# Moving 175 of the 800 count blocks from a stage of their own into the second message pass, and zeroing only the tail of each bucket

## Chip, cores and metric

The kernel runs on one core of one Trainium2 chip. The metric is the device time of one execution in microseconds. The core has TensorE (PE; its weight loads are listed as PEld), VectorE (DVE), ScalarE (ACT), GpSimd (POOL) and SyncE (SP), which in this kernel only issues transfers. Sixteen DMA engines carry the transfers.

## What is computed

A graph network over 12,500 nodes and 400,000 edges, which are sorted by `dst`. Layer 0 is an equivariant message layer of two passes over the edges, and layer 1 is three graph convolutions that reuse the same edges. What matters here, cut from the reference:

```python
w = relu(edge_attr @ w1 + b1) @ w2 + b2            # 320 weights for each edge
x = node_attr[dst]
msg = einsum("ei,eij->ej", x, wa) ...              # first pass
out = segment_sum(msg, src) / count                # by src, then a norm
s, v = s0[dst], v0[dst]                            # second pass: needs the first pass's nodes
msg = einsum("ei,eij->ej", s, wa) + einsum("eic,ec,eij->ej", v, sh1, wb)
node1 = segment_sum(msg, src) / count
# graph convolution: out[col] += norm * h[row], three times over the same edges
```

## The kernel before, in words

**Order of stages** (`build`, L2477 to L2549): `prepare`, `place_blocks`, `count_subs` (stage "blocks"), `place_edges` (stage "sort"), `node_products`, `send_count_pass` (first pass), `bucket_sums`, `mean_nodes`, `send_pass` (second pass), `bucket_sums`, then the norm and the three convolutions. Stages follow one another behind a barrier of all engines (`Scope.__exit__`, L131).

**Groups.** The edges are 625 groups of 640 (five tiles of 128). Both passes go over groups in rounds of five, and each group has one of five slots of every buffer (`group`, L103).

**Second pass** (`send_pass` with `second` true, L724). For each group, SP loads edge attributes, destinations, a window of node rows and unit vectors (L777 to L788). PE makes the hidden layer (L823), picks the node rows by a one-hot product (L828, L831), makes the 320 weights for each of five tiles (L844) and sums a degree row (L852). ACT evicts and makes the one-hot (L891 to L910). DVE multiplies the weights by the node rows (`multiply`, L1031), adds up (`add_up`, L1040), prepares the window (L961) and the dot products (L984, L988), copies the indices (L1019) and adds degrees (L973). POOL then issues five indirect transfers for each group (L808), which scatter the 640 messages to rows of a table in HBM, sorted by the bucket of `src`. DVE's `add_up(0)` waits until the transfers of the same slot, five groups earlier, have landed (L1038). The five weight tiles lie in five banks of PSUM, guarded in two lots (L842).

**The table** has 100 buckets of 4480 rows of 32 numbers. Rows that no message reaches must be zero, since `bucket_sums` reads all 4480.

**Counting.** The three convolutions use a dense count matrix. It is counted in 800 blocks of 500 edges; each block takes on DVE a one-hot (`pair_parts`) and four key one-hots (`pair_keys`), on PE eight products of 125x125 by 500 columns, on ACT one eviction, and for every five blocks a load of 30 KB and a store of 1250 KB. 625 blocks are counted inside the first pass, one beside each group (L1302, L1374, L1437, L1444). The other 175 are counted in the stage "blocks" (`count_subs`, L1502). In that stage POOL also zeroes the whole table with 20 transfers of 2800 KB (L1534).

**node_products** (L1094) computes, for all nodes, products that the first pass reads. PE, DVE and ACT fill a double-buffered stage, and SP stores two halves for each of 25 chunks. POOL has nothing to do there.

Of the kernel before, what the change touches and what calls it, by code (L numbers as in the profile page):

```python
# [6 lines left out]
BF16 = mybir.dt.bfloat16  # L7
I32 = mybir.dt.int32
# [8 lines left out]
N = 12500  # L17
E = 400000
P = 128
T = 5  # L20
# [41 lines left out]
SPAN, SPANS = 700, 20  # L62
# [3 lines left out]
HIDDEN = NGB // SUB - 35  # L66
# [657 lines left out]
def send_pass(nc, d, k, second):  # L724

    nin, nout = (NS + NV, NS) if second else (NS, NV + NS)
    table = d["between_terms"] if second else d["x_terms"]
    row = FT if second else NS
    width = ACC_F[second]
    at = 0 if second else NV  # L730
    one_at = at + FT
    msgw = at + width
    w1, b1, w2 = k["w1"][second], k["b1"][second], k["w2"][second]
    with Scope(nc, f"send{second}") as c:
        ea = c.sb("ea", [P, R, UP * P])
        unit = c.sb("unit", [P, R, T, NC])
        dst_q = c.sb("dst_q", [P, R, 2 * P], I32)
        win = c.sb("win", [P, R, 3 * row], BF16)
        win_q = c.sb("win_q", [P, R, 4, 3 * row], BF16)
        off_node = c.sb("off_node", [P, 2 * P])  # L740
        hot_t = c.sb("hot_t", [P, R, 2 * P], BF16)
        counts = c.sb("counts", [P, R])
        xrow = c.sb("xrow", [P, R, T, row])
        vdot = c.sb("vdot", [P, T, NV, NC])
        hT = c.sb("hT", [P, R, UP * P])
        prod = c.sb("prod", [P, T, nout, nin])
        msg = c.sb("msg", [P, R, T, msgw])
        off_key = c.sb("off_key", [P, T, NA])
        hot_b = c.sb("hot_b", [P, R, T, NA], BF16)
        place = c.sb("place", [P, T, NA])  # L750
        found = c.sb("found", [P, T])
        base = c.sb("base", [1, R, NA], F32R)
        over = c.sb("over", [1, NA])
        most = c.sb("most", [1, 1])
        idx = c.sb("idx", [P, R, T], I32)
        w_ps, h_ps, mix_ps, rank_ps = c.banks(T)

        loaded = [c.sem(f"loaded{i}") for i in range(R)]
        unit_in = [c.sem(f"unit_in{i}") for i in range(R)]
        landed = [c.sem(f"landed{i}") for i in range(R)]  # L760
        (preset, cleared, off_ready, hot_ready, win_ready, deg_made, deg_added, h_made, h_ready, x_made, x_ready, w_made, w_used, sums, dots, x_full,
         msg_ready, key_off, key_hot, label_in, ranked, base_ready, placed, finds, idx_ready, idx_kept, refills, unit_refills, sent, dve) = (
            c.sem(x) for x in ("preset", "cleared", "off_ready", "hot_ready", "win_ready", "deg_made", "deg_added", "h_made", "h_ready", "x_made",
                               "x_ready", "w_made", "w_used", "sums", "dots", "x_full", "msg_ready", "key_off", "key_hot", "label_in", "ranked",
                               "base_ready", "placed", "finds", "idx_ready", "idx_kept", "refills", "unit_refills", "sent", "dve"))

        with nc.Block() as block:
            @block.sync
            def _(sp):
                def step(s, j):  # L770
                    g, slot, turn = group(s, j)
                    first = sp.value_load(k["base_i"][0:1, bass.ds(g, 1)], min_val=0, max_val=N - W)
                    at_least(sp, h_made, g - R + 1)
                    at_least(sp, x_made, g - R + 1)
                    sp.sem_inc(refills, 1)
                    one = bass.ds(g, 1)
                    sp.dma_start(ea[0:FE, slot, :], d["ea_t"][one].rearrange("o f e -> (o f) e")[:, 0:UP * P]).then_inc(loaded[slot], 16)  # L777
                    sp.dma_start(ea[LOW:LOW + FE, slot, 0:GE - UP * P], d["ea_t"][one].rearrange("o f e -> (o f) e")[:, UP * P:GE]
                                 ).then_inc(loaded[slot], 16)
                    sp.dma_start(dst_q[:, slot, 0:P], d["dst_rows"][one, 0:4, :].rearrange("o t e -> (o t) e")  # L780
                                 .unsqueeze(1).to_broadcast([4, W, P])).then_inc(loaded[slot], 16)
                    sp.dma_start(dst_q[0:W, slot, P:2 * P], d["dst_rows"][one, 4:5, :].rearrange("o t e -> (o t) e")
                                 .to_broadcast([W, P])).then_inc(loaded[slot], 16)
                    sp.dma_start(win[:, slot, :], table[bass.ds(first, W), :]
                                 .unsqueeze(0).to_broadcast([4, W, 3 * row])).then_inc(loaded[slot], 16)
                    at_least(sp, x_full if second else msg_ready, g - R + 1)
                    sp.sem_inc(unit_refills, 1)
                    sp.dma_start(unit[:, slot, :, :], d["units"][one].rearrange("o p c -> (o p) c")).then_inc(unit_in[slot], 16)  # L788
# [1814 lines left out]
```

## Time and profile before

| | us |
|---|---|
| three runs | 13207.81, 13208.76, 13227.2 |
| median | 13208.76 |
| profiled execution, its own time | 13216.3 |
| its span | 13214.6 |
| PE / DVE / POOL / ACT busy | 9589.0 / 8741.4 / 6207.1 / 3642.5 |
| mean granted TensorE clock | 0.73 |

The span is what the profile covers; the time of the execution is 1.7 us longer. Busy shares are means over stages with different limits, so each stage is read by itself: a view by stretches gives busy time, granted clock (1.00 is 2.4 GHz, 0.50 is 1.2 GHz) and the share of the DMA engines for each stage. Waits are idle times of an engine with what ended them; "issue" is idle time that no other engine or transfer ended.

### The profile page before, as it was taken

How to read it: one execution, taken by the hardware profiler on the slowest of the kernel's cores; microseconds unless marked ns; L12 is line 12 of the kernel's file. 1: busy time of each engine (PE TensorE's matmuls, PEld its weight loads, DVE VectorE, ACT ScalarE, POOL GpSimd, SP SyncE). 2: the span in 40 equal slices, each digit the busy share in tenths (PEclk: the TensorE clock that was granted, in tenths of full speed). 3: DMA queues.
4: the chain of work that ended last, by engine and by line, in shares of the span. 5: the costliest groups of instructions: out<-in, count | busy, mean ns of one | idle time of the engine just before them, and what ended most of it. 6: DMA issues, size and time to landing. Idle time of an engine off the chain costs nothing. (4 is left out here: it accounts for less than half of the span.)

```text
span 13214.6 us, 242294 instructions
## 1 busy us (share of the span) xinstructions
PE 9589.0 (73%) x53568; PEld 5553.1 (42%) x53568; DVE 8741.4 (66%) x19847; ACT 3642.5 (28%) x9707; POOL 6207.1 (47%) x6306
## 2 busy tenths in 40 slices
PE   2857777777777775558888888888844657998655
PEld 0334444444444444434444444444433334444423
DVE  5947999999999998977777777777778223111211
ACT  1425555555555552012222222222200000000000
POOL 1005777777777773047777777777720000000000
PEclk9957888888888886665555555555555777998776
DMA  5554333333333333311111111111133763553464
GB/s 207 196 149 106 102 97 97 97 97 100 97 97 97 99 98 101 111 52 43 43 44 43 43 44 44 43 44 44 43 99 135 303 271 125 196 195 117 190 262 175
DMA packets 1123552, 1502.68 MB, mean 114 GB/s; under 512 B 476785, under 2 KB 950106, under 8 KB 1069324
## 3 DMA queue, kind: packets, MB, share of 16 engines
q1 hardware_dynamic: 912710, 1365.28, 32.0%
q0 software_dynamic: 210560, 134.55, 3.9%
q14 instruction: 216, 1.77, 0.0%
q8 instruction: 66, 1.08, 0.0%
HBM read 1078.67 MB, written 420.20 MB: 113 GB/s over the span
## 5 line engine op out<-in xcount | busy, mean ns | idle before, releaser
L1264 POOL DMA_INDIRECT table<-send_msg,send_idx x3125 | 3091.6, 989 | 970.1 <-issue 909.6
L808 POOL DMA_INDIRECT table<-send_msg,send_idx x3125 | 2995.8, 959 | 973.5 <-issue 810.8
L844 PE MATMUL send_joined<-fc_w,send_hT 49*128 49x320 f32 x6250 | 2097.6, 733 | 2.9 <-issue 1.4
L1040 DVE TENSOR_REDUCE send_msg<-send_prod 128x32 f32<-128x640 f32 x1250 | 1228.6, 983 | 1090.3 <-DMA table<-send_msg,send_idx 1090.3
L1968 DVE TENSOR_TENSOR aggT<-aggT,dense_bank 128x20 f32 x2400 | 422.0, 176 | 2158.6 <-DVE aggT L1968 1517.7
L1952 PE MATMUL dense_bank<-dense_ring,terms 125*64 125x500 fp8e4 x9600 | 1194.9, 408 | 611.6 <-DVE aggT L1968 582.6
L1302 PE MATMUL send_joined<-send_hot_k,send_hot_p 125*125 125x500 bf16 x5000 | 1494.3, 453 | 50.4 <-DVE send_hot_k L1444 27.8
L844 PEld LDWEIGHTS send_joined<-fc_w,send_hT 49*128 49x128 f32 x6250 | 1099.3, 311 | 501.0 <-issue 438.9
L1444 DVE TENSOR_SCALAR send_hot_k<-iota_k,send_keys 125x1000 bf16<-125x1000 f16 x2500 | 1292.1, 559 | 0.0
L1031 DVE TENSOR_TENSOR send_prod<-send_joined,send_xrow 128x640 f32<-128x640 f32 x1250 | 1235.2, 988 | 40.2 <-PE send_joined L844 5.0
L1302 PEld LDWEIGHTS send_joined<-send_hot_k,send_hot_p 125*125 125x125 bf16 x5000 | 830.4, 167 | 763.0 <-issue 561.4
L891 ACT ACTIVATE send_hT<-send_bank,fc_b 128x384 f32<-128x384 f32 x625 | 363.1, 581 | 2780.4 <-PE send_bank L823 2780.3
L1952 PEld LDWEIGHTS dense_bank<-dense_ring,terms 125*64 125x64 bf16 x9600 | 632.6, 119 | 1166.0 <-issue 826.1
L823 PE MATMUL send_bank<-send_ea,fc_w 128*128 128x384 f32 x1250 | 942.9, 854 | 62.7 <-DMA send_win<-between_terms 58.8
L1349 ACT ACTIVATE send_off_key<-iota_b,key 128x100 f32<-128x100 f32 x3125 | 894.6, 361 | 24.3 <-POOL send_stage L1255 24.3
L1314 PE MATMUL send_bank<-send_base,ones_r 1*128 1x100 f32 x625 | 193.5, 310 | 939.7 <-issue 939.7
L1677 PE MATMUL bucket_bank<-bucket_planes,bucket_hot 128*128 128x96 bf16 (+1 forms) x7000 | 418.3, 236 | 574.5 <-DVE bucket_planes L1662 569.7
L1289 PE MATMUL send_joined<-send_prods,send_hT 49*128 49x160 f32 x6250 | 707.4, 329 | 0.0
L1947 PE MATMUL dense_bank<-dense_ring,terms 125*128 125x500 fp8e4 x3200 | 699.7, 375 | 8.9 <-DMA dense_ring<-counts 8.9
L1279 PE MATMUL send_bank<-send_ea,fc_w 128*128 128x384 f32 x1250 | 680.9, 633 | 32.8 <-DMA send_ea<-in_ea_t 32.8
L1458 DVE TENSOR_TENSOR send_prod<-send_joined,send_hot_w 128x320 f32<-128x320 f32 x1250 | 652.8, 562 | 74.2 <-PE send_joined L1289 73.3
L1467 DVE TENSOR_REDUCE send_msg<-send_prod 128x40 f32<-128x320 f32 x1250 | 701.5, 561 | 0.0
(297 smaller groups left out, 12111.6 us busy)
## 6 DMA issues: line engine op xcount, KB each, us to landing
dense_ring<-counts SPq DMA_DIRECT2D x384, 1562.5 KB
counts<-send_stage SPq DMA_DIRECT2D x125, 1250.0 KB
bucket_planes<-table SPq DMA_DIRECT2D x200, 560.0 KB
table<-send_msg,send_idx POOLq DMA_INDIRECT x6250
send_prods<-products SPq DMA_DIRECT2D x3125, 30.6 KB
send_ea<-in_ea_t SPq DMA_DIRECT2D x1250, 72.0 KB
send_ea<-in_ea_t SPq DMA_DIRECT2D x1250, 48.0 KB
table<-blocks_zeros POOLq DMA_DIRECT2D x20, 2800.0 KB
```

Of the source, the lines that this page charges most:

```text
L808: pool.indirect_dma_start(rows, bass.IndirectOffsetOnAxis(ap=idx[:, slot, t:t + 1], axis=0), msg[:, slot, t, at:msgw], None).then_inc(land ...
L823: nc.tensor.matmul(h_ps[:, 0:UP * P], w1[:, :], ea[:, slot, :], start=True, stop=True).then_inc(h_made, 1)
L844: nc.tensor.matmul(w_ps[:, t, 0:nin * nout], hT[own, slot, t // 2 * P:(t // 2 + 1) * P], w2[own, :], start=True, stop=True).then_inc(w_mad ...
L1031: nc.vector.tensor_tensor(prod[:, lot, :, :], w_ps[:, lot, 0:nin * nout].rearrange("p t (o i) -> p t o i", i=nin), xrow[:, slot, lot, 0:ni ...
L1040: nc.vector.tensor_reduce(msg[:, slot, LOTS[n], 0:nout], prod[:, LOTS[n], :, :], AX.X, ALU.add).then_inc(sums, 1)
L1264: pool.indirect_dma_start(rows, bass.IndirectOffsetOnAxis(ap=idx[:, slot, t:t + 1], axis=0), msg[:, slot, t, at:msgw], None).then_inc(land ...
L1289: nc.tensor.matmul(joined[:, (odd + j) % 2 * 2 + t % 2, t // 2 * wide:(t // 2 + 1) * wide], hT[own, slot, t // 2 * P:(t // 2 + 1) * P], pr ...
L1302: mm = nc.tensor.matmul(block_ps[:, half, :], hot_p[:, half_slot, t, 0:QA], hot_k[:, half_slot, t, half * HALF:(half + 1) * HALF], start=( ...
L1349: ins = nc.scalar.activation(off_key[:, t, :], k["iota_b"][:, :], ACT.Abs, bias=k["key"][:, bass.ds(g * T + t, 1)])
L1444: return nc.vector.tensor_scalar(hot_k[:, (odd + j) % 2, t, :], k["iota_k"][:, :], keys[0:QA, odd, col:col + 1], keys[0:QA, odd, SUB * TA ...
L1467: nc.vector.tensor_reduce(msg[:, slot, PARITIES[n], 0:nout], prod[:, PARITIES[n], :, :], AX.X, ALU.add).then_inc(sums, 1)
L1952: mm = nc.tensor.matmul(bank[i][side:side + SIDE, 0:CW], left, counts[0:NP, :, a, :], start=(node < 2 and layer != 1), stop=(node >= NA - ...
```

## The change

The stage "blocks" goes. Its 175 blocks are counted in rounds 0 to 34 of the second pass, one beside each of its first 175 groups. `send_pass` becomes `send_again_pass`. In the rounds that count, the weights have only four banks: tiles 0 to 3 wait until DVE has multiplied all of the group before, and tile 4 takes the bank of tile 0 once the first multiply of its own group has read it. The degree row goes through ACT into SBUF instead of being read from PSUM by DVE. POOL clears the count stage before the second pass's loads start. The table is no longer zeroed as a whole: in `node_products`, POOL zeroes rows 3584 to 4479 of each bucket in four transfers (100 buckets x 128 pieces of 896 bytes, 11.5 MB in place of 57.3 MB). If a bucket ends up with fewer than 3584 rows, `flag4` now sends the kernel to its slow general path, as an overfull bucket did before.

```diff
-SPAN, SPANS = 700, 20
+LEAST = 28 * P
+AGAIN = 35
+HIDDEN = NGB // SUB - AGAIN
@@ node_products: new block for POOL
+                nc.gpsimd.memset(zeros[:, :], 0.0).then_inc(cleared, 1)
+                pool.wait_ge(cleared, 1)
+                table = d["table"][0:NA * CAP, :].rearrange("(b r) f -> b (r f)", b=NA)[:, LEAST * ACC_F[0]:].rearrange("b (q n) -> q b n", q=P)
+                lots = 4
+                for i in range(lots):
+                    some = slice(i * NA // lots, (i + 1) * NA // lots)
+                    pool.dma_start(table[:, some, :], zeros[:, :].unsqueeze(1).to_broadcast([P, NA // lots, tail])).then_inc(zeroed, 16)
+                pool.wait_ge(zeroed, 16 * lots)
@@ end of send_count_pass
-                link(nc.vector.tensor_scalar(k["flag4"][:, :], most[:, :], float(MID), None, ALU.is_gt))
+                link(nc.vector.tensor_reduce(fewest[:, :], over[:, :], AX.X, ALU.min))
+                link(nc.vector.tensor_scalar(most[:, :], most[:, :], float(MID), None, ALU.is_gt))
+                link(nc.vector.tensor_scalar(fewest[:, :], fewest[:, :], float(LEAST - MID), None, ALU.is_lt))
+                link(nc.vector.tensor_tensor(k["flag4"][:, :], most[:, :], fewest[:, :], ALU.max))
@@ send_again_pass, POOL
+                nc.gpsimd.memset(ea[:, :, :], 0.0).then_inc(cleared, 1)
+                nc.gpsimd.memset(dst_q[:, :, :], -W - P).then_inc(cleared, 1)
+                pool.wait_ge(cleared, 2)
+                nc.gpsimd.memset(stage[96:P, :, :], 0.0).then_inc(cleared, 1)
@@ send_again_pass, PE
+                def weights(s, j, odd, tiles):
+                    g, slot, turn = group(s, j)
+                    for t in tiles:
+                        if t == 0:
+                            pe.wait_ge(h_ready, g + 1)
+                        if narrow(s, odd):
+                            if t == 0:
+                                at_least(pe, w_used, g * 2)
+                            if t == 4:
+                                pe.wait_ge(w_used, g * 2 + 1)
...
+                def step(s, j, half, odd):
+                    if counting(s, odd):
+                        weights(s, j, odd, range(4))
+                        count(s * R + j - 1, (odd + j + 1) % 2)
+                        weights(s, j, odd, (4,))
...
+                    front(s, j, 2)
@@ send_again_pass, ACT
+                    nc.scalar.activation(deg[0:1, slot, :], mix_ps[0:1, DEG:DEG + W], ACT.Copy)
...
+                def step(s, j, half, odd):
+                    if j >= 2 and counting(s, odd):
+                        evict(s, j - 2, half, odd)
...
@@ send_again_pass, DVE
+                    multiply(PARTS[0], True)
+                    window(s, j, 2)
+                    if counting(s, odd):
+                        multiply(PARTS[1], False)
+                        add_up(0)
+                        pair_parts(s, j, half, odd)
+                        pair_keys(s, j, odd, 0)
+                        pair_keys(s, j, odd, 1)
+                        multiply(PARTS[2], True)
+                        pair_keys(s, j, odd, 2)
+                        dot(s, j, 1, 0)
+                        add_up(1)
+                        pair_keys(s, j, odd, 3).then_inc(pair_ready, 1)
...
+                    dot(s, j, 1, 1)
+                    kept_rows(s, j)
+                    degrees(s, j)
@@ build
-        count_subs(nc, d, k, "blocks", HIDDEN, NGB // SUB - HIDDEN, True)
-                    send_pass(nc, d, k, 1)
+                    send_again_pass(nc, d, k)
```

## Rows read from the trace of the kernel before

**Rows 1.** Busy time by stretches: from:to, length, engines (busy, instructions), PE clock, DMA share, GB/s
```profile
225.90:681.30 455.40, 357.40 (x1400) 148.35 (x1400) 381.27 (x875) 177.53 (x175) 27.08 (x22) 0.93 0.60 227
236.00:390.00 154.00, 103.36 (x381) 48.40 (x382) 109.82 (x240) 47.68 (x47) 17.36 (x20) 0.84 0.99 376
767.00:787.00 20.00, 0.00 (x0) 0.00 (x0) 0.00 (x0) 0.00 (x0) 0.00 (x0) 0.50 0.83 98
787.00:1042.00 255.00, 214.97 (x2000) 118.10 (x2000) 82.84 (x125) 83.40 (x125) 0.00 (x0) 0.50 0.78 187
1082.00:5125.00 4043.00, 3036.53 (x16208) 1869.36 (x16206) 3665.79 (x9360) 2283.03 (x6219) 3090.39 (x3124) 0.86 0.36 98
5754.00:9700.00 3946.00, 3335.65 (x12456) 1788.20 (x12455) 2770.88 (x5611) 1062.09 (x3107) 2993.40 (x3123) 0.56 0.19 43
```

**Rows 2.** POOL's scatters by line: ns min/median/max, first and last start
```profile
L1264 POOL DMA_INDIRECT table<-send_msg,send_idx x3125: 954/958/1396, 1082.0 to 5125.6; - x196
L808 POOL DMA_INDIRECT table<-send_msg,send_idx x3125: 954/958/1116, 5753.6 to 9701.3; - x196
```

**Rows 3.** Waits in the second pass: who waited for what, us, times, longest
```profile
DVE send_msg L1040 <- DMA table<-send_msg,send_idx: 1090.3, 613, 2.4
```

**Rows 4.** Timeline at both ends of the stage "blocks": start, us, instruction
```profile
225.90 8.43 POOL L1527 MEMSET blocks_stage<- 32x10000 int16 x1 [71.61 <-POOLq L135]
...
681.36 0.34 SPq L669 DMA_DIRECT2D sort_src<-in_src_pos  x1
```

**Rows 5.** Waits in node_products
```profile
DVE products_stage L1117 <- DMA products<-products_stage: 99.5, 23, 6.1
```

**Rows 6.** Timeline of DVE in the second pass, one group
```profile
8004.03 0.82 DVE L1040 TENSOR_REDUCE send_msg<-send_prod 128x32 f32<-128x640 f32 x1 [1.52 <-DMA table<-send_msg,send_idx]
...
8006.37 0.82 DVE L1031 TENSOR_TENSOR send_prod<-send_joined,send_xrow 128x640 f32<-128x640 f32 x1
...
8007.35 1.15 DVE L1031 TENSOR_TENSOR send_prod<-send_joined,send_xrow 128x960 f32<-128x960 f32 x1
```

**Rows 7.** Timeline of DVE in the first pass, where it counts
```profile
3008.53 0.41 DVE L1437 TENSOR_TENSOR send_hot_p<-iota_q,send_keys 125x504 bf16<-125x504 f16 x1
3008.86 0.54 DVE L1444 TENSOR_SCALAR send_hot_k<-iota_k,send_keys 125x1000 bf16<-125x1000 f16 x1
...
3009.71 1.43 DVE L1444 TENSOR_SCALAR send_hot_k<-iota_k,send_keys 125x1000 bf16<-125x1000 f16 x3
3011.06 1.05 DVE L1458 TENSOR_TENSOR send_prod<-send_joined,send_hot_w 128x320 f32<-128x320 f32 x2
```

**Rows 8.** Timeline of PE in the second pass at 1.2 GHz, one group
```profile
8006.66 1.65 PE L823 MATMUL send_bank<-send_ea,fc_w 128*128 128x384 f32 x2
...
8008.10 0.49 PE L828 MATMUL send_bank<-send_win_q,send_hot_t 128*128 128x112 bf16 x3
...
8008.38 0.29 PE L831 MATMUL send_bank<-send_win,send_hot_t 128*128 128x28 bf16 x3
...
8008.60 3.56 PE L844 MATMUL send_joined<-fc_w,send_hT 49*128 49x320 f32 x10
```

**Rows 9.** Timeline of PE at the second pass's start, at 2.4 GHz
```profile
5776.29 0.22 PE L852 MATMUL send_bank<-fold,send_counts 128*1 128x32 f32 x2 [0.94 <-DVE aggT L973]
...
5777.66 2.06 PE L844 MATMUL send_joined<-fc_w,send_hT 49*128 49x320 f32 x10
5780.66 0.22 PE L852 MATMUL send_bank<-fold,send_counts 128*1 128x32 f32 x2 [0.94 <-DVE aggT L973]
```

**Rows 10.** PE's eight count products in the first pass, at 1.2 and at 2.4 GHz
```profile
3014.33 3.54 PE L1302 MATMUL send_joined<-send_hot_k,send_hot_p 125*125 125x500 bf16 x8
...
3020.09 1.86 PE L1302 MATMUL send_joined<-send_hot_k,send_hot_p 125*125 125x500 bf16 x8
```

**Rows 11.** Waits of DVE for PE in the first pass
```profile
DVE send_place L1415 <- PE send_bank L1316: 254.0, 428, 4.2
DVE send_prod L1458 <- PE send_joined L1289: 73.3, 80, 3.5
```

More of the change, by code:

```diff
@@ L1101, in node_products @@
         ps = c.banks(8)[0]
-        loaded, made, moved_v, moved_a = (c.sem(x) for x in ("loaded", "made", "moved_v", "moved_a"))
+        tail = (CAP - LEAST) * ACC_F[0] // P
+        zeros = c.sb("zeros", [P, tail])
+        loaded, made, moved_v, moved_a, cleared, zeroed = (c.sem(x) for x in ("loaded", "made", "moved_v", "moved_a", "cleared", "zeroed"))
         stored = [c.sem(f"stored{i}") for i in range(2)]
@@ L1134, in _ @@
                     sp.wait_ge(stored[i], 16 * 4 * ((chunks + 1 - i) // 2))
+            @block.gpsimd
+            def _(pool):
+                nc.gpsimd.memset(zeros[:, :], 0.0).then_inc(cleared, 1)
[6 more added lines that the diff above has]
+                pool.wait_ge(zeroed, 16 * lots)
             @block.tensor
@@ new lines, in _, with counting, narrow, over_both @@
+                link(nc.vector.tensor_tensor(k["flag4"][:, :], most[:, :], fewest[:, :], ALU.max))
+def counting(s, odd):
+    return odd is not None and (not isinstance(s, int) or s < AGAIN)
+def narrow(s, odd):
+    return odd is not None and (not isinstance(s, int) or s <= AGAIN)
+def over_both(eng, step):
+    for s in range(3):
+        for j in range(R):
+            step(s, j, s // 2, s % 2)
+    with eng.Fori(1, AGAIN // 2) as q:
+        for odd in (1, 0):
+            for j in range(R):
+                step(q * 2 + (2 - odd), j, q + (1 - odd), odd)
+    for s in range(AGAIN, AGAIN + 2):
+        for j in range(R):
+            step(s, j, s // 2, s % 2)
+    with eng.Fori(AGAIN + 2, ROUNDS - 1) as s:
+        for j in range(R):
+            step(s, j, None, None)
+    for j in range(R):
+        step(ROUNDS - 1, j, None, None)
@@ L1504, in count_subs @@
+def count_subs(nc, d, k, stage_name, first, n):
     with Scope(nc, stage_name) as c:
@@ L1508, in count_subs @@
         stage = c.sb("stage", [P, 2, SUB * WORDS], I16)
-        zeros = c.sb("zeros", [P, SPAN])
         ps = c.banks(8)[0]
-        cleared, zeroed, asked, hot_ready, made, evicted = (c.sem(x) for x in ("cleared", "zeroed", "asked", "hot_ready", "made", "evicted"))
+        cleared, asked, hot_ready, made, evicted = (c.sem(x) for x in ("cleared", "asked", "hot_ready", "made", "evicted"))
         keys_in = [c.sem(f"keys_in{i}") for i in range(2)]
@@ L1528, in _ @@
                 pool.wait_ge(cleared, 1)
-                if clear:
-                    nc.gpsimd.memset(zeros[:, :], 0.0).then_inc(cleared, 1)
-                    pool.wait_ge(cleared, 2)
-                    table = d["table"][0:NA * CAP, :].rearrange("(q r) f -> q (r f)", q=P).rearrange("q (n m s) -> n q m s", n=SPANS, s=SPAN)
-                    for i in range(SPANS):
-                        pool.dma_start(table[i], zeros[:, :].unsqueeze(1).to_broadcast([P, NA * CAP // P * ACC_F[0] // SPANS // SPAN, SPAN])).then_inc(zeroed, 16)
-                    pool.wait_ge(zeroed, 16 * SPANS)
             @block.vector
@@ L2493, in first_pass @@
                 else:
-                    count_subs(nc, d, k, "allblocks", 0, HIDDEN, False)
+                    count_subs(nc, d, k, "blocks", 0, HIDDEN)
                     no_sums(nc, k)
```

577 lines of the change are left out of this document (262 added, 315 removed).

## Prediction

> **What bounds the kernel now.** The stages run one behind the other, so I read the profile stage by stage: first busy time by stretches, then, for each stage that the change touches, the line or wait that fills it.
>
> The stage "blocks" lasts from 225.90 us, its first instruction, to 681.36 us, where the sort's first load is issued [rows 4]. That is 455.5 us in which DVE is busy for 381 and POOL for 27 [rows 1]. It is DVE's counting, and nothing else of the kernel runs beside it except the zeroing, which fills the DMA engines to 0.99 for its first 154 us at 376 GB/s [rows 1].
>
> The second pass is bound by POOL. Its 3125 scatters start between 5753.6 and 9701.3 us [rows 2]: 3947.7/3124 = 1.264 us for each, 6.32 us for a group of five. DVE's largest wait there, 1090.3 us, is for those transfers, in 613 of 625 groups [rows 3]. DVE could go faster: from the first `add_up` at 8004.03 to the multiply at 8006.37 are 2.34 us, from there to the second multiply 0.98, and that takes 1.15, so a group costs DVE 4.47 us and it idles 1.85 [rows 6]. At the start of the pass, before the slots are used up, PE's degree products at 5776.29 and 5780.66 stand 4.37 us apart [rows 9], which is the same rate. PE is busy for 3336 of 3946 us, yet mostly at 1.2 GHz (clock 0.56) [rows 1].
>
> The first pass already counts one block beside each group. Its scatters are (5125.6 - 1082.0)/3124 = 1.294 us apart, 6.47 us for a group [rows 2]: POOL's again, 0.15 us slower than in the second.
>
> **Part 1, the stage "blocks" goes: -455.5 us.** The sort's loads depend on nothing that the stage made, so its first load moves to where the stage's first instruction stood. The barrier and semaphore clearing lie inside the 455.5 [rows 4].
>
> **Part 2, the tails are zeroed in node_products: +20 us.** The bytes are 11.5 MB (100 buckets x 896 rows x 128 B). At 376 GB/s at a share of 0.99 [rows 1] they take 30 us of all DMA engines. They are issued at the stage's start, while the engines are at 0.83 with the loads on which the first product waits (20 us) [rows 1]; afterwards the stage runs at 0.78, and DVE waits 99.5 us in 23 of 25 chunks for the stores [rows 5]. So the stage is near its transfer limit: a transfer put in front of it is only partly hidden. Lower end 0 (255 us x 0.22 of idle engine time, 56 us, would hold it); upper end 35 (nothing hidden and small pieces a bit slower). I take 20, nearer the upper end, since all of it comes first and the loads share the engines with it. POOL is idle in this stage, so issuing costs nothing, and SP's queue gets nothing more.
>
> **Part 3, the second pass starts later: +8.4 us.** Its loads, PE and ACT now wait for a third memset, of the same shape as the one of 8.43 us [rows 4]. POOL does it alone behind the other two, and nothing covers it.
>
> **Part 4, 175 groups count.** DVE gets one `pair_parts` (start to next start 3008.53 to 3008.86, 0.33 us) and four `pair_keys` (three from 3009.71 to 3011.06, 0.45 each) [rows 7]: 2.13 us. The second multiply is cut in two, one more instruction, about 0.05. So DVE needs 4.47 + 2.13 + 0.05 = 6.65 us a group, which is more than POOL's 6.32 and also than the 6.47 that POOL needs beside counting. **DVE becomes the bound of these rounds.**
>
> PE has to keep up in a new order: weights 0 to 3, the count products, weight 4, the next front. At 2.4 GHz the group takes 4.37 - 0.94 = 3.43 us [rows 9] and the count products 1.86 [rows 10], 5.3 us. From the end of DVE's last multiply of the group before: weights 0 to 3 take about 1.65 (four fifths of 2.06), and the key one-hots for the count are ready after 0.45 + 0.13 + 1.06 + 0.45 = 2.1 us of DVE's work. The count ends at 4.0 and weight 4 at 4.4, which DVE needs only about 6.2 us after that point. So PE has 1.8 us in hand. At 1.2 GHz the same is 3.0 + 3.54 + 0.7 = 7.2 us [rows 8, 10], one too many. Both levels occur where the kernel counts today: the clock is 0.86 in the first pass against 0.56 in the second [rows 1]. I expect the counting rounds near the first pass's level, with DVE stalled now and then. The first pass bounds that: there DVE waited 254.0 + 73.3 us for PE, 0.52 us a group [rows 11]. Lower end 0, upper end 0.52; I take 0.15, because PE's slack here covers one slow stretch. Period 6.8 us.
>
> Extra: (6.80 - 6.32) x 175 = 84 us. SP gets 35 key loads and 35 stores of 1250 KB over some 1190 us: at 376 GB/s [rows 1] 3.4 us each, some 120 us of the engines in all, where their share is 0.19, and the loads run two groups ahead. SP also waits for evictions of the round before last, long done, with only later loads behind it. ACT gets one eviction (0.99 us in the first pass, 177.53/175 = 1.01 here [rows 1]) and one small copy for degrees, busy then for some 3 of 6.8 us. POOL's instructions do not change in number.
>
> **Part 5, the other 450 groups: 0.** Five banks again and the same five scatters at 1.264 us; POOL bounds them at 6.32 us, and DVE, PE and ACT have the idle time shown above. The degree row costs one ACT copy and saves PE its wait of 0.94 us for DVE [rows 9], neither of them on POOL's path.
>
> **Sum:** -455.5 + 20 + 8.4 + 84 = -343 us. The profiled execution took 13216.3 us and would take 12873; the median of the runs is 7.5 us lower, so I say **12866 us**. For this kernel about 0.2% (26 us) can be told from no change.
>
> **A rule against it.** In the first pass the scatters are 1.294 us apart and in the second 1.264 [rows 2], though DVE's key one-hots run in only one of the two; beside them POOL loses 0.03 us a scatter. The Trainium skill (SBUF — State Buffer, "Who interferes with whom") says that VectorE's `tensor_scalar` in a 2-port mode locks GpSimd out of a shared port pair for the whole instruction, and that descriptors cannot be written meanwhile. The trace shows little of that: by the rule in full, counting would have slowed the first pass far more.
>
> **Rivals.**
>
> *A, PE stays at 1.2 GHz in the counting rounds: slower than before.* The place is PE's queue. A group then takes 1.65 + 0.49 + 0.29 + 3.56 [rows 8] + 3.54 [rows 10] + 0.27 for degrees = 9.8 us, and (9.8 - 6.32) x 175 = 609 us, so -455.5 + 28 + 609 = +182: 13391 us. It decides from a period of 6.32 + 427/175 = 8.76 us. For it: the second pass is at 0.56 although PE is busy for 85% of it, and node_products is at 0.50 at 84% [rows 1]. Against it: in the stage "blocks" and in the first pass, with the same count products, it is 0.93 and 0.86. Chance 0.08, of which 0.02 ends within 0.2% of no change.
>
> *B, PE is at 1.2 GHz about half of the time and sets the pace:* (9.8 + 5.3)/2 = 7.55 us, +215, net -212: 12997 us. For it: four banks couple PE and DVE more tightly than before. Chance 0.15.
>
> *C, the lock.* If POOL lost the whole of the key one-hots, 4 x 0.45 us, its group would be 6.32 + 1.8 = 8.1 us: +315, net -112: 13097 us. That is what the page's rule would do here; against it stand the 0.03 us of the first pass. Chance 0.04.
>
> *D, POOL stays the bound*, because DVE's instructions pack better than I add them: 6.47 us, +26, zeroing hidden: -421, 12788 us. Chance 0.13.
>
> *E, the change does not do what it says:* a bucket has fewer than 3584 rows and the general path runs, at thousands of us more. The mean is 400,000/100 = 4000 rows for random sources. Chance 0.01.
>
> My forecast has the rest, 0.59.
>
> **Numbers.** Range 12785 to 13005: it takes in D and B and leaves out A, C and E, 0.13, plus some of B's far side. Faster by over 0.2%: forecast, B, C and D, 0.91. Within: 0.02. Slower: A's rest and E, 0.07.
>
> **What would show it.** Right: no stage before the sort; node_products longer by 10 to 30 us with the delay before its first product; the first 175 groups of the second pass at about 6.8 us with DVE busy nearly throughout and POOL waiting for DVE's indices; the rest at 6.32 us with the scatters 1.264 us apart; a clock of about 0.8 in the counting rounds. Wrong: PE busy throughout the counting rounds and DVE waiting for `joined` (A or B), scatters longer than 1.0 us beside the key one-hots (C), or POOL without a gap there (D).

## The result, and the profile after

Before 13208.28 us (median of 4 runs, 13205.55 to 13227.2), after **13044.92 us** (4 runs, 13039.22 to 13055.68): ratio 0.9876, 95% interval 0.9862 to 0.9889. The change makes the kernel faster by 163 us. I had said 12866, with a range up to 13005: the direction was right, the size was not, and 40 us of it lie outside the range.

I cut both spans at the scatters of the two passes, 13214.6 and 13047.7 us, -166.9 in all. The busy time by stretches of the kernel after answers to [rows 1]: the sort, node_products, the first pass, the counting rounds of the second pass, and its other rounds.

```profile
225.70:332.60 106.90, 0.03 (x4) 0.03 (x4) 60.11 (x43) 0.00 (x0) 7.45 (x9) 1.00 0.35 97
332.60:600.00 267.40, 214.94 (x2000) 118.00 (x2000) 82.81 (x125) 83.08 (x125) 0.00 (x0) 1.00 0.86 217
636.00:4757.00 4121.00, 2916.63 (x16212) 1756.02 (x16211) 3610.55 (x9364) 2320.68 (x6219) 3091.50 (x3124) 0.86 0.34 96
5396.00:6650.00 1254.00, 1048.31 (x4940) 543.16 (x4938) 1180.73 (x2640) 462.07 (x1237) 907.84 (x883) 0.88 0.27 75
6650.00:9490.00 2840.00, 2529.42 (x8912) 1265.99 (x8912) 1977.85 (x4020) 852.42 (x2667) 2156.78 (x2243) 0.51 0.18 43
```

The scatters of both passes, by line, answer to [rows 2]:

```profile
L923 POOL DMA_INDIRECT table<-send_msg,send_idx x3125: 957/962/1401, 636.4 to 4757.2; - x196
L1288 POOL DMA_INDIRECT table<-send_msg,send_idx x3125: 956/962/1219, 5395.6 to 9488.8; - x196
```

| Stretch | Before | After | Difference | Forecast |
|---|---|---|---|---|
| start to the sort's first load | 681.4 | 225.7 | -455.7 | -455.5 |
| from there to the first scatter | 400.7 | 410.7 | +10.1 | +20 |
| first pass | 4043.6 | 4120.8 | **+77.2** | 0 |
| between the passes | 628.0 | 638.4 | +10.4 | +8.4 |
| second pass, the groups that count now (175) | 1106.0 | 1244.8 | **+138.8** | +84 |
| second pass, the other groups | 2841.7 | 2848.5 | +6.8 | 0 |
| behind the last scatter | 3513.3 | 3558.9 | **+45.6** | 0 |

Two of the three large misses, the first pass and the stretch behind the last scatter, lie in loops that the change does not touch. In the first pass the waits have changed. Here they are in the kernel after (engine, line, waited for: us, times, longest):

```profile
ACT send_stage L1033 <- DMA counts<-send_stage: 965.2, 123, 11.2
...
PE send_joined L961 <- ACT send_stage L1033: 708.7, 115, 9.5
...
DVE send_prod L1117 <- PE send_joined L948: 468.9, 117, 7.5
```

In the kernel before, the last of these is the 73.3 us of [rows 11], and the first two are

```profile
ACT send_stage L1374 <- DMA counts<-send_stage: 32.0, 6, 7.2
...
PE send_joined L1302 <- ACT send_stage L1374: 19.5, 5, 5.8
```

So in the kernel after, ACT waits for the store of counts to land, PE for ACT, and DVE for PE. SP issues that store. SP's own timeline, across the end of one turn of its loop, says where: before,

```profile
3003.73 0.36 SPq L1239 DMA_DIRECT2D send_unit<-units  x1
3004.35 0.59 SPq L1213 DMA_DIRECT2D counts<-send_stage  x1
3005.66 0.37 SPq L1221 DMA_DIRECT2D send_keys<-block_keys  x1
```

and after:

```profile
3009.94 0.36 SPq L898 DMA_DIRECT2D send_unit<-units  x1
3010.55 0.60 SPq L872 DMA_DIRECT2D counts<-send_stage  x1
3015.80 0.36 SPq L880 DMA_DIRECT2D send_keys<-block_keys  x1
```

Between the store and the keys lies nothing but the loop's branch. From the branch to the next instruction SP takes 0.28 us (median of 61) before and 4.24 us after, 254 us in all against 17. The page's list of queues has a row that answers to this, the instruction packets (number, MB, share), first before and then after:

```profile
q14 instruction: 216, 1.77, 0.0%
```
```profile
q14 instruction: 599, 4.91, 0.1%
```

A packet has 8192 bytes (4.91 MB/599 is 8197). In the first pass the records show next to none before (18) and 314 after, five in each turn of the loop. So the same loop is now loaded again in every turn.

**Where the loops stand.** In the compiled program an instruction has 64 bytes, so a packet is a block of 128. SP's loop of the first pass has 327 instructions. Counted from the start of SP's program it begins at instruction 620 before and at 579 after, since the code of the stage "blocks" in front of it is gone. In the kernel after, one packet of each turn starts within the gap at the branch, and the others when SP is 5, 15, some 146 and some 270 instructions into the loop. If SP asks for the next block each time it passes a border, and the packet starts 9 to 13 instructions later, the borders lie 5, 133 and 261 instructions in, at 584, 712 and 840, and the next one at 968. From 620 to 946 the loop touches three blocks, from 579 to 905 it touches four. That gives the theory that the experiments test: **a loop that touches three blocks stays loaded, one that touches four is fetched again in every turn** (theory A). The Trainium skill (Runtime: NRT & Kernel Launch, "Instruction fetch mechanics") says that most engines hold 32 KiB, 512 instructions, that they are refilled in blocks of 16 KiB (256 instructions), that prefetch is sequential, and that a taken branch to a page outside the window stalls for a fetch. The stall at the branch agrees with the trace; the size of a refill doesn't, since the packets here have 8192 bytes, and the measurement decides. Four blocks of 128 are those 512; if the next block is always fetched ahead, three are left for a loop, although by size alone 327 would fit at any place. This reason for theory A is an estimate worked out from the page's figure, and no run tests it by itself.

The same counting explains the tail. DVE's loop in the three sums by block has 306 instructions. The gap at its branch is, for the first, second and third sum, 0.27, 3.7 and 3.0 us before, and 3.8, 0.3 and 3.4 us after; the first sum takes 711.1 us before and 773.7 after.

In the counting rounds of the second pass DVE has a loop of 362 instructions. Its timeline in the kernel after, at the end of a turn of ten groups:

```profile
6058.20 0.53 DVE L1470 TENSOR_SCALAR send_hot_k<-iota_k,send_keys 125x1000 bf16<-125x1000 f16 x1
6058.65 0.21 DVE L1455 TENSOR_REDUCE send_xrow<-send_vdot 128x20 f32<-128x60 f32 x1
6058.78 0.16 DVE L1478 COPY send_idx<-rows 128x5 int32 x1
6058.85 0.17 DVE L1440 TENSOR_TENSOR aggT<-aggT,send_deg 1x32 f32 x1
6061.50 0.82 DVE L1489 TENSOR_TENSOR send_prod<-send_joined,send_xrow 128x640 f32<-128x640 f32 x1 [2.48 <-issue]
```

"<-issue" says that DVE waited for nothing that the profile shows, and an instruction packet starts at 6059.4. DVE's branch back is at 6058.4, and the next instruction of any kind comes at 6061.2.

### The profile page after: what moved, and what is told of

It is laid out like the page before. It is cut to its first block and busy times, and to the rows that moved or that the text cites. A ratio compares the mean times of both kernels' runs of the same rounds, so it can differ in the third digit from the quotient of the medians.

```text
span 13047.7 us, 240819 instructions
## 1 busy us (share of the span) xinstructions
PE 9354.9 (72%) x53568; PEld 5308.0 (41%) x53568; DVE 8694.8 (67%) x20030; ACT 3754.5 (29%) x10332; POOL 6265.3 (48%) x6290
## 3 DMA queue, kind: packets, MB, share of 16 engines
q14 instruction: 599, 4.91, 0.1%
## 5 line engine op out<-in xcount | busy, mean ns | idle before, releaser
L923 POOL DMA_INDIRECT table<-send_msg,send_idx x3125 | 3092.5, 990 | 1046.7 <-issue 900.5
L1288 POOL DMA_INDIRECT table<-send_msg,send_idx x3125 | 3065.0, 981 | 1051.7 <-issue 791.9
L961 PE MATMUL send_joined<-send_hot_k,send_hot_p 125*125 125x500 bf16 x5000 | 1423.0, 436 | 1185.7 <-ACT send_stage L1033 708.7
L1333 PE MATMUL send_joined<-fc_w,send_hT 49*128 49x320 f32 x6250 | 1977.9, 682 | 94.6 <-DVE send_prod L1489 93.3
L961 PEld LDWEIGHTS send_joined<-send_hot_k,send_hot_p 125*125 125x125 bf16 x5000 | 746.0, 158 | 1912.0 <-issue 1682.0
L1489 DVE TENSOR_TENSOR send_prod<-send_joined,send_xrow 128x640 f32<-128x640 f32 (+2 forms) x1430 | 1261.0, 882 | 125.9 <-issue 79.9
L1333 PEld LDWEIGHTS send_joined<-fc_w,send_hT 49*128 49x128 f32 x6250 | 1006.4, 285 | 631.0 <-issue 432.2
L1033 ACT ACTIVATE send_stage<-send_joined 125x1000 int16<-125x1000 f32 x625 | 633.1, 1013 | 1258.7 <-DMA counts<-send_stage 965.2
L1303 PE MATMUL send_bank<-send_ea,fc_w 128*128 128x384 f32 x1250 | 884.1, 804 | 71.2 <-DMA send_win<-between_terms 67.6
L948 PEld LDWEIGHTS send_joined<-send_prods,send_hT 49*128 49x128 f32 x6250 | 573.1, 202 | 281.3 <-issue 280.0
```

The costliest lines, as they stand in the source:

```text
L923: pool.indirect_dma_start(rows, bass.IndirectOffsetOnAxis(ap=idx[:, slot, t:t + 1], axis=0), msg[:, slot, t, at:msgw], None).then_inc(land ...
L948: nc.tensor.matmul(joined[:, (odd + j) % 2 * 2 + t % 2, t // 2 * wide:(t // 2 + 1) * wide], hT[own, slot, t // 2 * P:(t // 2 + 1) * P], pr ...
L961: mm = nc.tensor.matmul(block_ps[:, half, :], hot_p[:, half_slot, t, 0:QA], hot_k[:, half_slot, t, half * HALF:(half + 1) * HALF], start=( ...
L1288: pool.indirect_dma_start(rows, bass.IndirectOffsetOnAxis(ap=idx[:, slot, t:t + 1], axis=0), msg[:, slot, t, :], None).then_inc(landed[slo ...
L1303: nc.tensor.matmul(h_ps[:, 0:UP * P], w1[:, :], ea[:, slot, :], start=True, stop=True).then_inc(h_made, 1)
L1333: nc.tensor.matmul(joined[:, t % 4 if narrow(s, odd) else t, 0:nin * nout], hT[own, slot, t // 2 * P:(t // 2 + 1) * P], w2[own, :], start= ...
```

## The experiments

Idle instructions are semaphore increments that nobody waits for:

```python
def pad(eng, sem, n):
    for _ in range(n):
        eng.sem_inc(sem, 1)
```

**1. SP's loop of the first pass put back to its old place**, in the kernel after.

```diff
@@ send_count_pass, block.sync
+                pad(sp, spare, 41)
                 firsts = [sp.alloc_register(f"first{t}") for t in range(T)]
...
                     sp.wait_ge(stored[odd], 16 * ((ROUNDS + 1 - odd) // 2))
+                pad(sp, spare, 87)
```

> The kernel after, with 41 idle instructions more on SP ahead of the first pass and 87 behind it (128 together, so that SP's later code keeps its place within a block of 128 instructions, the 8192 bytes of one instruction packet). Nothing that the engines compute or move is changed. 41 puts SP's loop of the first pass at instruction 620, where it stands in the kernel before; in the kernel after it is at 579. Theory A (place of the code): in the kernel after this loop of 327 instructions touches four blocks and does not stay loaded, so SP fetches at each branch back (4.2 us in the trace of after, 0.28 us before). Here the gap is back to 0.3 us, the first pass from its first to its last scatter takes 4044 us (+-5) in place of 4120.8, the instruction queue shows none of its packets in that stretch, and the time is 13045 - 77 + 0 to 5 for the idle instructions: 12968 to 12973 us. Rival B: the first pass is slower since its first groups come while the zeroing of the table is fresh or since its store of counts falls otherwise in time; then the pass stays at 4120 us and the time at 13045 us.

Measured: 12974.97 us (12972.05 to 12976.19), 2 us above what I expected, with the first pass at 4046.5 us, the gap at 0.28 us and 19 packets in the pass.

```profile
L932 POOL DMA_INDIRECT table<-send_msg,send_idx x3125: 954/958/1402, 642.1 to 4688.6; - x196
```

SP again does what it did before (timeline, across the branch):

```profile
3020.18 0.60 SPq L879 DMA_DIRECT2D counts<-send_stage  x1
3021.49 0.36 SPq L887 DMA_DIRECT2D send_keys<-block_keys  x1
```

Rival B, by which the pass is slower for what comes before it or for where its store falls, is out.

**2. The reverse in the kernel before**: `pad(sp, spare, 87)` ahead of the pass and 41 behind it, nothing else.

> The kernel before, with 87 idle instructions more on SP ahead of the first pass and 41 behind it: its loop of the first pass moves from instruction 620 to 707, which lies within a block of 128 as 579 does (both 67 behind a multiple of 128). Theory A: with nothing of the change in it, the first pass goes from 4043.6 us to 4121 us (+-5), with a gap of 4.2 us at each of 60 branches back and five instruction packets in each turn of the loop, and the time is 13208 + 77 + 0 to 6 = 13285 to 13291 us, ratio 1.0058 to 1.0063. Rival B: 13208 to 13214 us, the first pass as before.

Measured: 13296.87 us (ratio 1.0063, 1.0047 to 1.008), gap 4.25 us, 314 packets, first pass 4119.2 us:

```profile
L1273 POOL DMA_INDIRECT table<-send_msg,send_idx x3125: 954/958/1387, 1079.9 to 5199.1; - x196
```

The loss is made in full without any part of the change. It costs 75.6 us in the pass itself (4119.2 - 4043.6). The time is 6 us above the range that I gave, and the kernel before took 7 us more on this chip (13215.18); the ratio is the one expected.

**3. DVE's counting loop of the second pass**: 36 idle instructions ahead of it, 92 behind, which moves it from instruction 1830 to 1866.

> The kernel after, with 36 idle instructions more on DVE ahead of its loops of the second pass and 92 behind them. In the counting part DVE runs a loop of 362 instructions, which in the kernel after touches four blocks of 128, shows five instruction packets in each turn of about 71 us and once in each turn a gap of 2.14 us on DVE ahead of the branch. 36 puts it where three blocks hold it. Theory A: the gap and the packets go, and as DVE is the busiest engine there, the 175 counting groups are faster by 16 x 2.14 = 34 us (7.12 to 6.92 us a group): 13011 us (+-8). Rival C: the counting groups are set by the chain between DVE and PE (DVE waits for PE, POOL for DVE), and the gap is made up elsewhere: 13045 us, the period still 7.12 us.

Measured: 13002.71 us (13002.03 to 13008.63). The 175 groups take 1195.9 us, 6.83 us each in place of 7.11, 48.9 us less where 34 were expected. That is 3.1 us for each of 16 turns, of which the gap that I had counted is 2.14; what takes the rest is not shown. DVE at the end of a turn, where the gap stood:

```profile
6023.46 0.15 DVE L1485 COPY send_idx<-rows 128x5 int32 x1
6023.53 0.17 DVE L1447 TENSOR_TENSOR aggT<-aggT,send_deg 1x32 f32 x1
6023.74 0.83 DVE L1496 TENSOR_TENSOR send_prod<-send_joined,send_xrow 128x640 f32<-128x640 f32 x1
```

**4. DVE's loops of the tail**: 80 idle instructions behind the second pass.

> The kernel after, with 80 idle instructions more on DVE behind its loops of the second pass: only DVE's code behind the pass moves. The three sums by block there have a DVE loop of 306 instructions and 14 turns each. In the kernel after the first and the third show a gap of 3.4 to 3.8 us at each branch back, the second 0.3 us; 80 puts all three where three blocks of 128 hold them. Theory A: gaps of 0.3 us in all three. The first sum, 711.1 us in the kernel before (no gap) and 773.7 after, goes back to about 712 us; the second stays; the third, 768.4, falls by 0 to 50 us (its gaps add up to 61 us; in the second such gaps cost nothing): 12935 to 12985 us. Rival B: the first sum is slower for another reason (what the new order leaves in the queues or in memory), and the time stays at 13045 us.

Measured: 12929.71 us (12928.53 to 12937.09), 115 us less, and 5 us more of a gain than I had allowed for. The gaps are 0.3 us in all three sums, and the sums take 712.4, 1087.9 and 714.8 us, where the kernel after has 773.7, 1087.0 and 768.4. Two stretches of the kernel after, the first and the second sum:

```profile
9992.00:10765.00 773.00, 415.17 (x3200) 228.36 (x3200) 140.92 (x800) 0.00 (x0) 0.00 (x0) 0.75 0.65 266
10906.00:11993.00 1087.00, 1055.79 (x6400) 480.27 (x6400) 140.88 (x800) 0.00 (x0) 0.00 (x0) 0.99 0.51 189
```

and the same in this run:

```profile
9986.00:10698.00 712.00, 409.87 (x3200) 226.96 (x3200) 140.72 (x800) 0.00 (x0) 0.00 (x0) 0.79 0.70 288
10838.00:11926.00 1088.00, 1056.92 (x6400) 480.52 (x6400) 140.69 (x800) 0.00 (x0) 0.00 (x0) 0.99 0.51 188
```

In the first sum PE waits for DVE's small additions, so DVE's gaps show in full. In the kernel after:

```profile
PE dense_bank L1977 <- DVE aggT L1993: 311.4, 30, 13.5
```

The third sum has the same products and gains 53.6 us; its gaps at the branch add up to 61 us after and to 20 here. In the second, PE is busy for 1056 of 1088 us, and in the kernel before that sum hides 58 us of gaps (1088.7 us).

**5 and 6. Both kernels with every loop well placed.** After: 41/87 on SP, 36/44 on DVE. Before: 60 on DVE behind its second pass.

> The kernel after with all three placements together: 41 and 87 idle instructions on SP around the first pass, 36 and 44 on DVE around the second. Theory A (each stretch lost time to its own fetches, and they don't overlap): the gains measured one by one add up, 70 + 42 + 115 us off 13045, so 12818 us (+-8). Rival: some of it is made up by the next bound, and the sum is smaller by tens of us.

> The kernel before, with 60 idle instructions on DVE behind its second pass, which puts the DVE loops of all three sums by block where three blocks of 128 instructions hold them; its SP loop of the first pass is well placed already. Theory A: the first sum stays at 711 us, the second at 1088 (its gaps go and nothing comes of it), the third goes from 784.8 to 715 us: 13208 - 70 = 13138 us (+-8). With that both kernels stand where no loop is badly placed, and the change alone is worth the distance of this run to that of the placed kernel after: about 13138 - 12818 = 320 us. Rival: the third sum stays at 785 us in this kernel, 13208 us.

Measured, on one chip: after 12804.45 us (12801.61 to 12806.82), ratio 0.9691 (0.9678 to 0.9704) to the kernel before; before 13142.91 us (13138.28 to 13144.0), ratio 0.9947. The gains add up, and a little over: 240.5 us for the three together, where one by one they gave 227 (70 + 42 + 115), 6 us beyond what I had allowed. By stretches the same three shrink by nearly the same amounts as alone (first pass 4041.5 us, the 175 groups 1194.7, behind the last scatter 3443.3). The third sum of the kernel before falls from 784.8 to 714.6 us. **With the code placed alike, the change is worth 13142.91 - 12804.45 = 338.5 us**, for the 320 that I expected at this point. By stretches (spans 13136.5 and 12799.8): before the first pass -439.4, first pass +0.2, between the passes +9.4, the 175 groups +89.3, the others +0.5, behind the last scatter +3.2. The placed kernel after beats both kernels.

**7 and 8. Who sets the pace of the counting rounds.** In the placed kernel after, first PE and then DVE gets idle work in each of the 175 groups (in 8, DVE's idle instructions around the pass are 21 and 34, since its loop grows to 372):

```diff
@@ send_again_pass, count (7)
                     pe.sem_inc(turns, 1)
+                    for half in range(2):
+                        nc.tensor.matmul(block_ps[:, half, :], hot_p[:, half_slot, 0, 0:QA],
+                                         hot_k[:, half_slot, 0, half * HALF:(half + 1) * HALF], start=True, stop=True)
@@ send_again_pass, DVE's step (8)
                         pair_keys(s, j, odd, 1)
+                        nc.vector.tensor_scalar(extra[:, (odd + j) % 2, :], k["iota_k"][:, :], ..., ALU.is_equal, ALU.mult)
```

> The placed kernel after, with two idle matmuls of 500 columns (0.43 us each) ahead of each of PE's 175 counts in the second pass; they write what the count then writes over, so nothing computed changes. Theory A (DVE sets the pace of the counting groups): the 175 groups take 1195 us as in the placed kernel, up to 20 us more. Rival C (PE, or the chain between PE and DVE, sets it): 175 x 0.86 = 150 us more at most, 75 us if half of it shows.

> The placed kernel after, with one TENSOR_SCALAR more on DVE (0.573 us, into a tile that nobody reads) in each of the 175 counting groups; nothing computed changes, and DVE's loops stay well placed. Theory A (DVE sets the pace): 175 x 0.573 = 100 us more, that is 1295 us (+-15) for the 175 groups. Rival C (PE or the chain sets it): 1195 to 1220 us.

Measured: 12824.74 us (ratio 0.9694) and 12867.84 us (ratio 0.9726); this chip ran the kernel before at 13232.15, 0.15% slower than the chip of 5 and 6. The 175 groups take 1195.5 us with PE's extra work (1194.7 without) and 1243.5 us with DVE's. By stretches, without extra work, with PE's and with DVE's:

```profile
5320.00:6515.00 1195.00, 948.18 (x4900) 500.21 (x4900) 1174.80 (x2621) 457.83 (x1225) 924.98 (x875) 0.96 0.28 78
```
```profile
5320.00:6515.00 1195.00, 988.08 (x5246) 533.14 (x5247) 1179.49 (x2620) 458.54 (x1229) 914.11 (x868) 0.99 0.28 78
```
```profile
5332.00:6576.00 1244.00, 973.28 (x4900) 510.17 (x4898) 1230.17 (x2794) 458.27 (x1224) 971.24 (x876) 0.94 0.27 75
```

PE's idle products were to cost up to 150 us. They are busy for 108, the real count products got faster (clock 0.99 in place of 0.96), and PE's busy time rises by 40 us. The dose is smaller than planned, and PE had room for all of it. DVE is busy for 1174.8 of 1195 us. One instruction more in each group makes it 1230.2 of 1244, 55 us more, and the stretch is 49 us longer. So DVE sets the pace. POOL is busy for 46 us more too (its scatters get longer beside DVE's key one-hots, see rival C below), but it doesn't set the pace: it waits for DVE in nearly every group, without and with the extra instruction:

```profile
POOL table L1298 <- DVE send_msg L1510: 49.7, 163, 0.3
```
```profile
POOL table L1299 <- DVE send_msg L1511: 51.8, 170, 0.3
```

I had expected 1295 us (+-15) if DVE sets the pace; 1243.5 is less than that and more than the 1220 of the rival. DVE by groups of instructions, without the extra work (busy, mean ns):

```profile
L1480 DVE TENSOR_SCALAR send_hot_k<-iota_k,send_keys 125x1000 bf16<-125x1000 f16 x638 | 354.3, 575 | 0.0
L1499 DVE TENSOR_TENSOR send_prod<-send_joined,send_xrow 128x640 f32<-128x640 f32 (+1 forms) x479 | 340.0, 710 | 17.5 <-PE send_joined L1343 10.6
```

and with it:

```profile
L1500 DVE TENSOR_TENSOR send_prod<-send_joined,send_xrow 128x640 f32<-128x640 f32 (+1 forms) x477 | 336.3, 705 | 9.8 <-PE send_joined L1344 3.4
L1481 DVE TENSOR_SCALAR send_hot_k<-iota_k,send_keys 125x1000 bf16<-125x1000 f16 x635 | 331.9, 542 | 0.0
...
L1521 DVE TENSOR_SCALAR send_extra<-iota_k,send_keys 125x1000 bf16<-125x1000 f16 x159 | 84.0, 529 | 0.0
```

The four others of their kind took 33 ns less each, 0.13 us a group, and DVE's wait for PE fell from 17.5 to 9.8 us. Instructions of one kind also overlap on DVE: from start to start the key one-hots stand 0.45 us apart [rows 7] although each is listed with more. 0.45 - 0.13 - 0.05 = 0.27 us a group, times 175 is 47 us. I put it down to that; it is worked out, not tested by itself. What the rounds take with less work on PE or on DVE was not measured.

**9. The zeroing issued behind the loads of node_products** (`pool.wait_ge(loaded, 16 * 8)` ahead of it).

> The placed kernel after, in which POOL issues the zeroing of the sorted table in the products by node only once the loads of that stage have landed. In the kernel after PE's first product waits 169.6 us for these loads, in the kernel before 112.7, and the stretch from the sort's first load to the first scatter is 10 us longer. Theory A (the stage is set by the bytes that the queues move in all, whenever they are issued): within 5 us of 12804. Rival D (the 57 us at the start are a loss of their own, made up only in part): 10 to 30 us faster.

Measured: 12825.83 us on the slower chip, ratio 0.9694 (0.9678 to 0.971) against 0.9691 for the placed kernel; the first scatter comes at 646.8 in place of 641.4 us. So issuing the zeroing later gains nothing. PE's first product still has its long wait, 168.5 us where the kernel after has 169.6, although the zeroing now comes behind its loads. I had misread that wait: it counts from PE's last work, which stands before the sort. In the kernel after:

```profile
159.99 3.02 PE L1887 MATMUL places_bank<-places_first,ones 1*125 1x400 f32 x4 [122.04 <-DVEq L1895]
332.57 2.77 PE L806 MATMUL products_joined<-products_xT,products_w2y 16*64 16x250 f32 x24 [169.56 <-DMA products_w2y<-in_w2y]
```

and in the kernel before:

```profile
672.48 1.90 PE L1565 MATMUL blocks_joined<-blocks_hot_k,blocks_hot_p 125*125 125x500 bf16 x8 [0.23 <-DVE blocks_hot_k L1551]
787.05 3.19 PE L1148 MATMUL products_joined<-products_xT,products_w2y 16*64 16x250 f32 x28 [112.67 <-DMA products_w2y<-in_w2y]
```

From the sort's first load to PE's first product are 106.9 us after and 105.7 before. The 57 us by which the two waits differ are no loss at all.

**10. SP's loop moved on by 31 more**, 72 idle instructions ahead.

> The kernel after, with 72 idle instructions on SP ahead of the first pass and 56 behind it, 31 more ahead than the 41 that gave 12975 us. Theory A (what matters is how many blocks of 128 the loop touches): at instruction 651 it reaches into a fourth block again, by 10 instructions, so the gaps at the branch and the packets are back, the first pass takes 4120 us (+-5), and the time is 13045 us (+-8). Rival B (the idle instructions themselves, by the delay that they give SP, are what helped): 12975 us.

Measured: 13148.9 us, ratio 0.9937 (0.992 to 0.9954).

```profile
L932 POOL DMA_INDIRECT table<-send_msg,send_idx x3125: 955/962/1398, 640.3 to 4854.4; - x196
```

The packets are back (314), and rival B, by which the idle instructions themselves help, is out: with 31 idle instructions more the pass takes 4214.1 us in place of 4046.5 (this chip is the slower one of 7 and 8, where the placed kernel's pass took some 11 us more). But I had expected 4120 us and 13045, and it is worse than that, by 93 us in the pass (some 80 with this chip's 11 us taken off). The gap is 5.91 us in place of 4.24. At 651 the loop ends 10 instructions into its fourth block, so the fetch of the block behind that has just been asked for when SP branches back, and the block at the target would have to wait for it. The trace fits: two packets start within the gap, 2.1 and 4.2 us behind the branch, where the kernel after has one. Which of them is the target's isn't shown.

**11. The store of counts moved away from the branch** (`if j == 2` in place of `if j == R - 1`), in the kernel after, the loop at its place.

> The kernel after, in which SP issues the store of counts of the first pass behind the third group of each five instead of behind the fifth, so it no longer lies right ahead of the branch back; the loop keeps its 327 instructions and its place at instruction 579, four blocks. Theory A1 (the gap is the time of fetching instructions alone): 4.2 us at the branch as in the kernel after, the first pass 4120 us (+-8), the time 13045 us. Theory A2 (the packets of the fetch wait behind the store's 1250 bytes by 512 rows, which keep the DMA engines at 1.00 for 3.5 us): the gap falls to about 2 us, the size of DVE's gap in the second pass, and the first pass takes 4044 to 4090 us.

Measured: 13076.1 us (13065.38 to 13076.52), ratio 0.9897 (0.9881 to 0.9914). The gap fell from 4.24 to 2.56 us, as A2 says, and the packet in it starts some 1.1 us behind the branch in place of 2.7. So 1.7 us of the gap come from the store ahead of the branch. But the pass did not get faster, though A2 expects 4044 to 4090 us: it takes 4152.8, 32 more than after. (The store moves in packets of 2500 bytes, not 1250.) Nobody waits for the store any more (965.2 us after), and PE waits for the loads of edge attributes instead, 8.8 us in the kernel after and here

```profile
PE send_bank L938 <- DMA send_ea<-in_ea_t: 1052.3, 420, 6.0
```

Why the store in the middle makes these loads late stays open. SP's sum of gaps is not simply what the pass loses.

## Why the prediction was right or wrong

*Part 1, -455.5:* right, -455.7.

*Part 2, +20 for the tails:* of the right kind, 10.1 measured in the 0 to 35 that I gave, but not where I put it. Only 1.2 us of it lie before the stage's first product; from there to the first scatter the kernel after takes 303.8 us and the kernel before 294.9. The stage runs at a share of 0.86 of the DMA engines where it ran at 0.78, so more of the idle transfer time holds the zeroing than I assumed. Experiment 9 shows that issuing it later gains nothing.

*Part 3, +8.4:* right, the stretch that holds it grows by 9.4 to 10.4.

*Part 4, 6.80 us a group:* right for the work, wrong for the kernel as it stood. DVE became the bound (experiments 7 and 8), PE kept up (at a clock of 0.88 in the kernel after, 0.96 in the placed one) with DVE waiting for it now and then, and in the well placed kernel the group takes 6.83 us and the part is +89.3, for the +84 of my sum. In the kernel after it takes 7.11, since DVE's loop of 362 instructions, in place of one of 137 before, touches four blocks where it stands: 49 us.

*Part 5, the other 450 groups:* right, 6.32 us a group before and 6.33 after.

*The step that failed* is one that I never wrote down: that code keeps its time wherever it stands. The sum has no term for the first pass and the tail, so it put them at nothing without a reason, and they gave +77.2 and +45.6 us; and Part 4 took DVE's new loop as if its instructions were always loaded. The sum by my own terms was -343, and with the code placed alike it is -338.5, with no stretch more than 5.3 us from its term. What I missed was 75.6 us (SP's loop of the first pass, experiment 2), 49 (DVE's counting loop, experiment 3) and a net 46 in the tail (two badly placed sums after, one that showed before; experiments 4 and 6). They add up to 170 us; the measured miss is 13044.92 - 12866 = 179, and the 9 us between are spread over small differences such as the other groups' 6.8.

*The rivals:* A and B fall with the clock of 0.88, PE busy for 1048 of 1254 us and PE's extra products hidden in full. C falls by its price, but the sign that I gave for it, scatters longer than 1.0 us beside the key one-hots, did show. A median over the whole pass, 958 ns in experiment 3, hides it, since 450 of the 625 groups don't count. In the counting groups of the placed kernel:

```profile
L1298 POOL DMA_INDIRECT table<-send_msg,send_idx x872: 954/1078/1752, 5320.4 to 6509.2; - x175
```

The mean there is 1057 ns (924.98 us for 875), against 959 in the pass of the kernel before, and with one more key one-hot (experiment 8) it is 1109. So POOL loses 0.1 us a scatter and 0.5 us a group, where C had 1.8, and that hides behind DVE's work: POOL still waits for DVE in 163 of the 175 groups. My 0.03 us a scatter, from the first pass, was too small for these rounds. D falls since DVE's work shows. E did not occur. My range had the right width for the doubts that I listed, and none for this one. The row that would have told me was in the profile of before: "<-issue" waits and gaps at the branch in its second and third sums, and 216 instruction packets, while the first pass had hardly any, with a loop of 327 instructions on SP.

## What to carry to other kernels

Removing or adding code ahead of a loop moves the loop. Where its body is longer than two blocks of 8192 bytes, 256 instructions, ask the compiled program how many blocks it touches at the new place, and look at the instruction queue's packets and at the time from a branch to the next instruction before believing any other difference. Compare two versions only when their long loops are placed alike; otherwise a gain of 338 us can read as 163. A few dozen idle instructions settle it: here they took off another 240 us (13044.92 - 12804.45). A loop cut to fewer groups a turn should do it too, but no run here tried that.

## What the hardware showed that I had not expected

- **Place of a loop.** 327 instructions on SP from 620: 0.28 us at the branch; from 579, 4.24; from 707 (in the kernel before), 4.25; from 651, 5.91. On DVE 306 instructions showed 3.0 to 3.8 us or 0.3, 362 instructions 2.1 us once a turn or none. All of these fit "three blocks stay, four don't", with borders 128 apart. With borders 256 apart they don't: 579 and 707 would then touch a different number of blocks, and one of them should be as good as 620. Length alone doesn't decide either: DVE's loop of the first pass has 312 instructions, more than the 306, and shows 0.3 us in both kernels; PE's loops, over 580 instructions as compiled, showed no such gap (0.1 to 0.2 us).
- **PE's clock** in node_products was 0.50 before [rows 1] and 1.00 after, at about the same busy share (0.84 and 0.80). In both kernels the sort lies ahead of the stage, and PE does nothing in it for 106 us. The clock differs already there: before, it falls behind the stage "blocks",

```profile
600.00:681.00 81.00, 69.03 (x280) 26.86 (x280) 73.69 (x173) 36.29 (x36) 0.00 (x0) 0.97 0.34 129
681.00:787.00 106.00, 0.00 (x0) 0.00 (x0) 60.12 (x43) 0.00 (x0) 0.77 (x4) 0.50 0.32 83
```

  and after, where PE has been busy for 3.6 us since the start, the rows show 1.00 throughout. What keeps it at either level through node_products isn't shown. The stage did not get faster by it, as transfers set its pace.
- **One more DVE instruction** of 529 ns cost 0.28 us a group (48.8/175), on an engine that sets the pace (experiment 8).
